# A recommender tower: part of the row transposes done by VectorE in 32 by 32 blocks, and a twelfth looked-up feature in the second pair

## The diff under test

Where the ids of the pairs count from 0: in pair 1, units 4, 6 and 8 are turned by VectorE between the one-hot parts of lookups 4, 6 and 8 (a quarter of the unit ahead of each part), and unit 13 behind the dot copies of the even chunk. Pair 2 does the same, and unit 3 behind the dot copies of the odd chunk; pair 3 has units 3, 4, 6 and 8. A unit is 16 `transpose` instructions, each over 32 partitions and 128 elements, in blocks of 32 by 32; each reads the gathered rows and writes straight to `feat`. These units' r steps leave TensorE's and ScalarE's strings. Pair 1 looks up twelve features, so that its unit 7 (the odd feature) is not gathered. Waits count the units turned by each engine apart.

```diff
--- before.py
+++ after.py
@@ -13,7 +13,7 @@
 NF = F + 1
 SMALL = min(ROWS)
 
-LOOKUPS = (12, 11, 11, 11)
+LOOKUPS = (12, 12, 11, 11)
 NO = min(LOOKUPS)
 ONEHOT = [f for f in range(F) if ROWS[f] == SMALL][:max(LOOKUPS)]
 GATHERED = [f for f in range(F) if f not in ONEHOT]
@@ -56,19 +56,26 @@
 
 
 
+BLOCK = 32
+AMID = [{}, {4: 4, 6: 6, 8: 8}, {4: 4, 6: 6, 8: 8}, {4: 4, 6: 6, 8: 8}]
+BEHIND_D = [None, None, 3, 3]
+BEHIND_E = [None, 13, 13, None]
+
+
+
 
 
 FIRST = ("i0 s0 i1 s1 l0 c0 i2 s2 l1 c1 i3 s3 r0 l2 c2 i4 s4 r1 l3 c3 i5 s5 r2 l4 c4 s6 i6 r3 l5 c5 s7 i7 r4 "
          "l6 c6 s8 i8 r5 l7 c7 s9 i9 r6 f l8 c8 s10 i10 l9 c9 s11 i11 r8 l10 c10 r9 j0 l11 c11 e0 e1 e2 e3 r10 j1 "
          "e4 e5 g j2 e6 e7 r11 j3 j4 j5")
 SECOND = ("l0 q12 l1 q13 q14 d0 d1 d2 d3 d4 d5 d6 c0 d7 c1 o0 r0 o1 o2 r1 o3 r2 o4 "
-          "l2 c2 r3 i6 l3 c3 r4 i7 l4 c4 r5 i8 l5 c5 i9 l6 c6 r6 i10 l7 c7 r7 f l8 c8 r8 l9 c9 r9 l10 c10 r10 "
-          "j0 m0 g m1 e0 e1 r11 e2 e3 e4 e5 e6 e7 r12 m2 j1 m3 r13 j2 j3 m4 r14 j4 j5")
-LEAD = "l0 l1 r0 o0 o1 r1 d0 d1 d2 d3 d4 d5 d6 c0 d7 c1 r2 o2 r3 o3 o4 r4 "
-THIRD = (LEAD + "l2 c2 l3 c3 r5 i6 l4 c4 r6 i7 l5 c5 i8 r7 f l6 c6 i9 l7 c7 r8 i10 l8 c8 r9 l9 c9 l10 c10 r10 "
-         "j0 m0 g m1 r11 e0 e1 e2 e3 r12 e4 e5 e6 e7 r13 m2 j1 m3 r14 j2 j3 m4 j4 j5")
-LAST = (LEAD + "l2 c2 l3 c3 r5 i6 l4 c4 r6 i7 l5 c5 i8 r7 f l6 c6 i9 l7 c7 r8 i10 l8 c8 r9 l9 c9 r10 g l10 c10 r11 "
-        "m0 m1 r12 e0 e1 e2 e3 r13 e4 e5 e6 e7 r14")
+          "l2 c2 r3 i6 l3 c3 i7 l4 c4 r5 i8 l5 c5 i9 l6 c6 i10 l7 c7 i11 f l8 c8 l9 c9 r9 l10 c10 r10 l11 c11 "
+          "j0 m0 g m1 e0 e1 r11 e2 e3 e4 e5 e6 e7 r12 m2 j1 m3 j2 j3 m4 r14 j4 j5")
+LEAD = "l0 l1 r0 o0 o1 r1 d0 d1 d2 d3 d4 d5 d6 c0 d7 c1 r2 o2 o3 o4 "
+THIRD = (LEAD + "l2 c2 l3 c3 r5 i6 l4 c4 i7 l5 c5 i8 r7 f l6 c6 i9 l7 c7 i10 l8 c8 r9 l9 c9 l10 c10 r10 "
+         "j0 m0 g m1 r11 e0 e1 e2 e3 r12 e4 e5 e6 e7 m2 j1 m3 r14 j2 j3 m4 j4 j5")
+LAST = (LEAD + "l2 c2 l3 c3 r5 i6 l4 c4 i7 l5 c5 i8 r7 f l6 c6 i9 l7 c7 i10 l8 c8 l9 c9 r9 g l10 c10 r10 "
+        "m0 r11 m1 e0 e1 e2 e3 r12 e4 e5 e6 e7 r13 r14")
 TAIL = "k2 d0 d1 d2 d3 d4 d5 d6 d7 k3 k4 o0 o1 o2 o3 o4 m0 m1 m2 m3 m4"
 ORDER = [FIRST, SECOND, THIRD, LAST, TAIL]
 WEIGHT_DMAS = ZC + 6
@@ -86,10 +93,42 @@
     return sum(LOOKUPS[:j])
 
 
+def has_odd(j):
+
+    return LOOKUPS[j] == NO
+
+
 def unit_no(j, u):
 
 
-    return UNITS * j - (j > 0) + u - (j == 0 and u > ALONE)
+    return UNITS * j - sum(not has_odd(i) for i in range(j)) + u - (not has_odd(j) and u > ALONE)
+
+
+def on_vector(j, u):
+
+    return u in AMID[j].values() or u in (BEHIND_D[j], BEHIND_E[j])
+
+
+def turned_no(j, u, vector):
+
+
+    return sum(on_vector(i, v) == vector for i in range(j + 1) for v in range(UNITS)
+               if (i, v) < (j, u) and (v != ALONE or has_odd(i)))
+
+
+def turned_order(j, u):
+
+
+    order = [v for i in range(NPAIR) for v in [(i, w) for w in [BEHIND_D[i]] + list(AMID[i].values()) + [BEHIND_E[i]]]
+             if v[1] is not None]
+    return order.index((j, u))
+
+
+
+assert all(turned_order(j, u) == turned_no(j, u, True)
+           for j in range(NPAIR) for u in range(UNITS) if on_vector(j, u))
+
+UNIT_AT = [(j, u) for j in range(NPAIR) for u in range(UNITS) if u != ALONE or has_odd(j)]
 
 
 def pair(row):
@@ -183,6 +222,7 @@
         onehot_read = sem("onehot_read")
         transposed = sem("transposed")
         transposed_out = sem("transposed_out")
+        turned = sem("turned")
         looked_up_out = sem("looked_up_out")
         dots_done = sem("dots_done")
         dots_out_act = sem("dots_out_act")
@@ -244,7 +284,8 @@
         def _(sp):
             def load_idx(j):
                 if j >= 2:
-                    sp.wait_ge(transposed, unit_no(j - 1, 0))
+                    sp.wait_ge(transposed, turned_no(j - 1, 0, False))
+                    sp.wait_ge(turned, turned_no(j - 1, 0, True))
                 sp.dma_start(idx_sb[:, j % 2, :], idx[j]).then_inc(idx_loaded[j % 2], DMA)
 
             def load_ids(m):
@@ -328,7 +369,7 @@
                     for u in range(IDSLOTS, NO - 2):
                         load_ids(looked(j) + u)
                     make_z(n - 1)
-                    for u in range(NO - 2, NO):
+                    for u in range(NO - 2, LOOKUPS[j]):
                         load_ids(looked(j) + u)
                     load_dense(n + 1)
                 if j < NPAIR - 1:
@@ -353,13 +394,17 @@
             nc.gpsimd.iota(diag, [[1, P]], base=0, channel_multiplier=-1).then_inc(iotas_made, 1)
 
             for j, u in itertools.product(range(NPAIR), range(UNITS)):
-                if j == 0 and u == ALONE:
+                if u == ALONE and not has_odd(j):
                     continue
                 i = unit_no(j, u)
                 if u == 0:
                     pool.wait_ge(idx_loaded[j % 2], DMA * (j // 2 + 1))
                 if i >= RING:
-                    pool.wait_ge(transposed, i - RING + 1)
+                    last_j, last_u = UNIT_AT[i - RING]
+                    if on_vector(last_j, last_u):
+                        pool.wait_ge(turned, turned_no(last_j, last_u, True) + 1)
+                    else:
+                        pool.wait_ge(transposed, turned_no(last_j, last_u, False) + 1)
                 for k in range(2):
                     f = ODD if u == ALONE else UNIT[u % (ALONE + 1)][k]
                     for t in range(TILES):
@@ -386,7 +431,7 @@
                 nc.scalar.activation(feat_view(n % 2, [-1])[:, 0], dense_sb[:], ACT.Copy).then_inc(dense_out, 1)
 
             def transposed_to_feat(j, u):
-                i = unit_no(j, u)
+                i = turned_no(j, u, False)
                 act.wait_ge(transposed, i + 1)
                 nc.scalar.activation(unit_view(u), tr_ps[:, i % 2], ACT.Copy).then_inc(transposed_out, 1)
 
@@ -463,6 +508,20 @@
                                                    float(part * PROWS + c), None, ALU.is_equal)
                 last.then_inc(onehot_made, 1)
 
+            def turn_blocks(j, u, quarter):
+
+                slot, turn = unit_no(j, u) % RING, unit_no(j, u) // RING
+                if quarter == 0:
+                    dve.wait_ge(rows_loaded[slot], DMA * TILES * 2 * (turn + 1))
+                    dve.wait_ge(dots_done, GUNITS * (2 * j if u >= ALONE else 2 * j - 1))
+                ids = slice(quarter * BLOCK, (quarter + 1) * BLOCK)
+                for b in range(P // BLOCK):
+                    ds = slice(b * BLOCK, (b + 1) * BLOCK)
+                    dst = unit_view(u)[ds].rearrange("p k (t b) -> p k t b", t=TILES)[:, :, :, ids]
+                    last = nc.vector.transpose(dst, rows[ids, slot, :, :, ds])
+                if quarter == P // BLOCK - 1:
+                    last.then_inc(turned, 1)
+
             def dots_to_sbuf(n):
                 for v in range(GUNITS):
                     dve.wait_ge(dots_done, n * GUNITS + v + 1)
@@ -494,13 +553,21 @@
                     for i in range(PLACES, 2 * PARTS + PLACES):
                         make_part(looked(j) + i // PARTS, i % PARTS)
                     dots_to_sbuf(n - 1)
+                    if BEHIND_D[j] is not None:
+                        for quarter in range(P // BLOCK):
+                            turn_blocks(j, BEHIND_D[j], quarter)
                     layer3(n - 2)
-                    for i in range(2 * PARTS + PLACES, NO * PARTS):
+                    for i in range(2 * PARTS + PLACES, LOOKUPS[j] * PARTS):
+                        if i // PARTS in AMID[j]:
+                            turn_blocks(j, AMID[j][i // PARTS], i % PARTS)
                         make_part(looked(j) + i // PARTS, i % PARTS)
                 if j < NPAIR - 1:
                     for i in range(PLACES):
                         make_part(looked(j + 1) + i // PARTS, i % PARTS)
                 dots_to_sbuf(n)
+                if BEHIND_E[j] is not None:
+                    for quarter in range(P // BLOCK):
+                        turn_blocks(j, BEHIND_E[j], quarter)
                 if 0 < j < NPAIR - 1:
                     layer3(n - 1)
             dots_to_sbuf(NCH - 1)
@@ -511,15 +578,16 @@
         @block.tensor
         def _(pe):
             def transposes(j, u):
-                i = unit_no(j, u)
-                pe.wait_ge(rows_loaded[i % RING], DMA * TILES * 2 * (i // RING + 1))
+                slot, turn = unit_no(j, u) % RING, unit_no(j, u) // RING
+                i = turned_no(j, u, False)
+                pe.wait_ge(rows_loaded[slot], DMA * TILES * 2 * (turn + 1))
                 if i == 0:
                     pe.wait_ge(ident_made, 1)
                 if i >= 2:
                     pe.wait_ge(transposed_out, i - 1)
                 for k in range(2):
                     for t in range(TILES):
-                        last = nc.tensor.transpose(tr_ps[:, i % 2, k, t * P:(t + 1) * P], rows[:, i % RING, k, t, :],
```

(6 more changed lines are left out.)

## What the kernel has to compute

```python
e = jnp.stack([tbl_0[ids[:, 0]], ..., tbl_25[ids[:, 25]]], axis=1)      # (2048, 26, 128)
sd = jnp.einsum('bfd,bd->bf', e, dense)
ss = jnp.einsum('bfd,bgd->bfg', e, e)
pairs = ss[:, iu, ju]                                                   # upper triangle, 325
h = jnp.concatenate([dense, sd, pairs, dense], axis=1)                  # 607 (+ dense once more)
h = jnp.maximum(h @ W_top1 + b_top1, 0.0)                               # 512
h = jnp.maximum(h @ W_top2 + b_top2, 0.0)                               # 256
y = h @ W_top3
```

## Where the time went without the edit

| | |
|---|---|
| median of 3 runs | 360.7 us (359.28 to 361.94) |
| the profiled execution's own time | 362.38 us |
| its span | 360.4 us |
| TensorE (PE) busy | 337.9 us, 94% |
| VectorE (DVE) busy | 206.0 us, 57% |
| ScalarE (ACT) busy | 204.2 us, 57% |
| GpSimd (POOL) busy | 241.7 us, 67% |
| one-hot comparisons on VectorE (L462) | 141.6 us in 360 instructions |
| transposes on TensorE (L522) | 36.3 us in 236 matmuls, overlapping their neighbours |

### Its profile

The page is one execution under the profiler, slowest core; times in us unless marked ns, Lnnn a source line. Parts: engine busy times, 40 slices in busy tenths (PEclk is TensorE's granted clock), DMA queues, the critical chain, the costliest instruction groups (busy, mean ns, idle before and its releaser), DMA issues.

```text
span 360.4 us, 8260 instructions
## 1 busy us (share of the span) xinstructions
PE 337.9 (94%) x3388; PEld 289.1 (80%) x3388; DVE 206.0 (57%) x486; ACT 204.2 (57%) x267; POOL 241.7 (67%) x242
## 2 busy tenths in 40 slices
PE   0799999597999999999999999999999999999996
PEld 0677778486988888888988888898888888889885
DVE  0889998456408875528327777527336787145111
ACT  3278987384644665772663664872573656774111
POOL 5877777777777777777777777777777777700000
PEclk9999999989999999999999999999999999999999
DMA  6999829525375226245247242245227421204410
GB/s 153 237 251 237 211 65 261 154 68 150 95 159 136 60 52 145 60 112 144 54 101 185 72 110 79 64 96 145 71 71 177 111 66 50 54 20 106 119 39 1
DMA packets 46343, 40.93 MB, mean 114 GB/s; under 512 B 29040, under 2 KB 40424, under 8 KB 46307
## 3 DMA queue, kind: packets, MB, share of 16 engines
q1 hardware_dynamic: 38754, 24.94, 27.7%
q0 software_dynamic: 7552, 15.48, 17.3%
HBM read 34.64 MB, written 5.76 MB: 112 GB/s over the span
## 4 chain that ended last, share of the span: by engine, by line
PE 75%; DMA 7%; POOL 7%; issue 3%; SPq 3%; DVE 3%; ACT 1%; DVEq 0%
PE oh_ps L538 32%; PE dot_ps L556 16%; PE mlp_ps L574 15%; POOL rows L367 7%; PE mlp_ps L583 7%; PE tr_ps L522 6%; DMA rows<-tbl_dram,idx_sb 2%; DVE onehot L462 2%; DMA b_sb<-b_top_dram 2%; DMA dots_scratch<-dots 2%; DMA zt<-dots_scratch 1%; SPq L279 1%; SPq L292 1%; ACT feat L391 1%; DMA idx_sb<-idx_dram 0%
## 5 line engine op out<-in xcount | busy, mean ns | idle before, releaser
L367 POOL DMA_INDIRECT rows<-tbl_dram,idx_sb x236 | 241.2, 1022 | 73.3 <-issue 70.7
L462 DVE TENSOR_SCALAR onehot<-ids_bc 125x512 fp32r<-125x512 int16 x360 | 141.6, 445 | 33.6 <-PE oh_ps L538 19.6
L538 PE MATMUL oh_ps<-onehot,table_hi 125*128 125x512 f32 x360 | 116.0, 404 | 12.1 <-DVE onehot L462 12.0
L538 PE MATMUL oh_ps<-onehot,table_lo 125*128 125x512 f32 x360 | 112.4, 394 | 0.0
L399 ACT ACTIVATE feat<-oh_ps 128x512 f32<-128x512 f32 x45 | 54.8, 1217 | 63.5 <-PE oh_ps L538 62.3
L391 ACT ACTIVATE feat<-tr_ps 128x512 f32<-128x512 f32 x59 | 72.9, 1240 | 26.3 <-PE tr_ps L522 25.9
L538 PEld LDWEIGHTS oh_ps<-onehot,table_hi 125*128 125x128 f32 x360 | 66.0, 191 | 24.7 <-issue 12.9
L538 PEld LDWEIGHTS oh_ps<-onehot,table_lo 125*128 125x128 f32 x360 | 68.5, 190 | 14.9
L556 PE MATMUL dot_ps<-feat 128*54 128x52 f32 x2048 | 59.2, 216 | 6.5 <-DVE dots L471 2.8
L556 PEld LDWEIGHTS dot_ps<-feat 128*54 128x54 f32 x2048 | 55.9, 131 | 11.1 <-issue 7.6
L471 DVE COPY dots<-dot_ps 54x416 f32<-54x416 f32 x56 | 33.2, 595 | 38.8 <-PE dot_ps L556 38.1
(11 more groups left out here) (24 smaller groups left out, 65.4 us busy)
## 6 DMA issues: line engine op xcount, KB each, us to landing
ids_bc<-ids_t_dram SPq DMA_DIRECT2D x45, 128.0 KB, 3.9
dots_scratch<-dots SPq DMA_DIRECT2D x28, 175.5 KB
rows<-tbl_dram,idx_sb POOLq DMA_INDIRECT x236
dots<-tbl_dram SPq DMA_DIRECT2D x6, 480.0 KB
w_sb<-tbl_dram SPq DMA_DIRECT2D x3, 480.0 KB
zt<-dots_scratch SPq DMA_DIRECT2D x12, 117.0 KB
dense_sb<-dense_f_dram SPq DMA_DIRECT2D x8, 128.0 KB
zt<-tbl_dram SPq DMA_DIRECT2D x2, 480.0 KB
```

What stands on the lines that cost most here:

```text
L367: nc.gpsimd.indirect_dma_start(rows[:, i % RING, k, t, :], None, tables[f], bass.IndirectOffsetOnAxis(ap=idx_sb[:, j % 2, x:x + 1], axis=0 ...
L462: last = nc.vector.tensor_scalar(onehot_part(m, part)[:, c, :], ids_bc[0:TP, m % IDSLOTS, :], float(part * PROWS + c), None, ALU.is_equal)
L538: last = nc.tensor.matmul(oh_ps[:, m % 2, :], table[0:TP, u, row * D:(row + 1) * D], onehot_part(m, part)[:, c, :], start=(table is table_ ...
```

## A guess before measuring

TensorE was taken as the limit in the later pairs, with VectorE's turns making it wait: 360.7 - 2.5 us of TensorE work + 15 us of waits = 373, shaded to 372 us, range 361 to 386.

## Measured

Change in run time: +18.2%.

The changed kernel takes 426.7 us (median of 10, 425.4 to 430.4), the kernel before 361.3 us beside it: 1.182 times as long, 95% interval 1.177 to 1.187. That is 65 us slower, where 11 us were forecast.

The account below looks back on a forecast made before the run.

Parts of the forecast that it names:

- TensorE saves only 2.5 us: Later pairs: fourteen units' transposes leave TensorE (-6.2 us), the second pair's twelfth lookup adds 3.65 us; its work falls 2.5 us.
- turns inside the lookups make it wait for one-hot parts: Three turned units inside each later pair's lookups: TensorE waits about 0.5, 2.2 and 2.3 us, 15 us in three pairs.
- those behind the dot copies are free: Units turned behind the d and e copies fall into VectorE's idle time; no cost was put in the sum.
- ScalarE's and the gathers' relief buys nothing: Less work for ScalarE and the gathers gains no time, as TensorE hardly waits for them.
- the turn of a unit: On VectorE, 16 instructions of 128 elements at 0.2 us each, 3.2 us a unit.
- a stride penalty: Outputs 27 floats apart: a penalty on VectorE like ScalarE's (0.76 against 0.47 us) would give some 4.8 us a unit.
- the forecast's own scheme: Turned lookups: VectorE falls 2.9 us behind in each, prepared parts cover 2.4 us once, lookups between return 0.3 to 0.7 us.

## Afterwards

### Why the prediction was wrong

The main cause of the measured outcome: nine units are turned by VectorE inside lookups, for which VectorE was already busy 3.35 us where TensorE needs 3.65 us, and each takes 7.0 us there. (A unit is the rows of four gathers; a part is a quarter of a lookup's one-hot comparisons.) TensorE starves for one-hot parts, and in doing so it also loses its clock. With these nine turns taken out the kernel took 362.8 us, against 426.7 us with them and 361.3 us before.

- **The direction and the place were right, the size was not.** The forecast was 372 us, from 361 to 386. It said that TensorE saves only 2.5 us, that turns inside the lookups make it wait for one-hot parts, that those behind the dot copies are free, and that ScalarE's and the gathers' relief buys nothing. With the four turns behind dot copies kept and the nine others taken out, TensorE waited 11.8 us for one-hot parts, against 12.0 us before; one such turn took 6.89 us under 7.1 us of TensorE's layers. With no unit turned and only the twelfth lookup added, the kernel took 363.9 us, 1.8 to 4.4 us more than before, and TensorE's account for it was 3.2 us more.

- **The term that was mis-sized: the turn of a unit, 3.2 us forecast, 7.0 us measured.** I took 0.2 us for one of its 16 instructions, from two 256-element instructions that overlapped and followed each other by 0.34 us. One 128-element instruction had taken 0.23 us alone. The transposes don't overlap, and one took 0.424 us. With dense output a transpose takes 0.303 us, so 0.12 us of it is the stride of 27 floats between its outputs. A plain copy to the same strided places takes 0.305 us; as no dense copy was run, it stays open whether a copy pays for the stride too. The prediction did name a stride penalty (4.8 us a unit), but left it out of the sum, and it would still have been too small. The Trainium skill, in "SBUF — State Buffer" (section "Door 1: The DMA port swizzle"), says that each access to a new 16-byte line pays a penalty; by that rule every output 108 bytes apart would pay. The transposes agree with it, 0.424 against 0.303 us; for the copy no run here shows it.

- **With 7.0 us the forecast's own scheme is nearly right, at full clock.** That scheme adds up how far VectorE falls behind in a lookup, less what the parts prepared ahead and the lookups between give back. VectorE then falls 6.7 us behind in each turned lookup. The prepared parts cover 2.4 us of the first, and the lookups between give back 0.3 to 0.7 us: 4.3, 6.2 and 6.2 us, 50 us in three pairs, and 361.3 - 2.5 + 50 = 409 us. A kernel in which TensorE did most matmuls of the nine turned lookups twice, and whose clock stayed up, took 410.0 us. This checks the size only: its added matmuls may have cost time too.

- **The step that was missing altogether: the clock, some 17 us.** The forecast put nothing for it. Between the parts that came every 2.56 us TensorE stood still for up to 1.4 us, its granted clock fell from 1.00 to 0.82 and then to 0.70 and 0.51 of full speed in the stretches measured, that is partly and in the last almost wholly at 1.2 GHz, and the matmuls behind each turn, where TensorE was the limit again, took almost twice as long (eight in 3.62 us, against 2.13 us where the clock was up). This time comes on top of what the turns cost, since VectorE can prepare only three parts ahead and then waits itself (0.77 and 0.73 us behind one turned lookup) before it goes on to the next turn. With 108 matmuls added so that TensorE worked through most of those pauses the clock was 1.00 and the kernel took 410.0 us in place of 426.7 us. If the clock is all that the added matmuls changed for the better, 17 us is the least that the low clock took. The Trainium skill, in "TensorE: Matmul & The Clock Gate" (section "What's actually happening"), says that the throttled clock is the default and activity releases it. The trace agrees: 0.51 behind the pauses, 1.00 once they were filled.

- **The gathers** waited 57 us for places in the ring that VectorE freed late, a wait that didn't exist before. It set nothing: TensorE waited 0.4 us for rows in the whole span, and VectorE shows no wait for them.

- **The range** ended at 386 us. By the forecast's own scheme the 4.8 us a unit that it named leads to some 388 us (VectorE 4.5 us behind, waits of 2.1, 4.0 and 4.0 us in each of three pairs), so the range did not hold even that case. At full clock the measured 7.0 us lead to 409 us. The turn of a unit, taken from the spacing of overlapping instructions, made both the point and the range too low.

### What to carry to other kernels

Moving work to a less busy engine is decided stretch by stretch: VectorE was 57% busy over the whole, but 82 to 84% in the lookup stretches where nine of the thirteen units were put, and the same turn was free behind the dot copies. The price of an instruction that the kernel before doesn't have should be bracketed from above by its full duration with the operand layout that it will have, times its count (here 16 x 0.42 us), and not taken from how closely instructions of another kind follow each other. And a new periodic wait of TensorE may cost more than the wait: here the clock fell in the stretches behind it, and the matmuls there took twice as long.

### What was not expected of the hardware

- A transpose of 32 by 128 floats on VectorE took 0.424 us to outputs 27 floats apart and 0.303 us to dense ones, while a copy to the same strided places took 0.305 us (a dense copy was not run).
- TensorE paused for up to 1.4 us between one-hot parts, and its granted clock fell in these stretches. Giving it 108 needless matmuls there made the kernel 17 us faster (426.7 to 410.0 us), with the granted clock at 1.00 in place of 0.92.
- Two kernels with VectorE busy 267.8 and 268.2 us differed by 9 us, 402.4 against 393.6 us, in one execution each. TensorE's busy time for the same matmuls differed by 8.7 us, and the granted clock was 0.962 and 0.987.
